# The second part of a token mixer as three one-pass products of high and low parts

### Which function is being tuned?

```python
xn = _rms(x, w_norm_in)                        # x is the layernorm of the tokens
def ema_step(state, xt):
    state = lam * state + (1.0 - lam) * xt
    return (state, state)
_, ys = jax.lax.scan(ema_step, zeros, xh)      # along the 36 tokens of an image
ssm_out = ys.transpose(1, 0, 2, 3).reshape(b, s, d)
...
mixed = ssm_out + (p_medium + p_full)[:, None, None] * slr_out
mixed = mixed.at[:, -1:, :].add(p_full[:, None, None] * arc_ctx)
out = jnp.concatenate([mixed, xn], axis=-1) @ mix_w
out = residual + _rms(out, w_norm_out)
```

### What does the change do?

Part 1 of the mixer takes ssm and mix_ssm as high and low parts and makes three fp32r products for each of its two. ScalarE makes the high parts, GpSimd the low parts. The parts of ssm lie in f_hi and f_lo, those of mix_ssm in the last quarter of wp_hi and wp_lo, which the MLP fills later. In GpSimd's program the low parts stand between other work, and wf_low(3) has moved behind add_residual of group 0.

```diff
@@ -186,6 +186,7 @@
         lam_scan = sb("lam_scan", [P, DF, GT])
         one_minus_lam = sb("one_minus_lam", [P, DF])
         mix_ssm = sb("mix_ssm", [P, DF, D])
+        mix_ssm_hi, mix_ssm_lo = (x[:, 3 * WC:4 * WC].rearrange("p (f n) -> p f n", f=DF) for x in (wp_hi, wp_lo))
         rw2_b = sb("rw2_b", [P, 3, P])
         neg_lam = sb("neg_lam", [P, 1])
 
@@ -255,6 +256,7 @@
         rs2 = sb("rs2", [P, NT])
         cent, yhat = rms, out2
         f_hi, f_lo = sb("f_hi", [P, DF, T], F32R), sb("f_lo", [P, DF, T], F32R)
+        ssm_hi, ssm_lo = f_hi, f_lo
         relu = sb("relu", [P, NBUF, GT])
         square = sb("square", [P, NBUF, GT])
         count, result = xhat, a
@@ -359,7 +361,7 @@
         yt_ready fhi_ready flo_ready fc_ready relu_ready square_ready hidhi_ready hidlo_pool
         hidlo_dve y_ready count_ready result_ready out_sem w1first_in w1first_hi row_zero row_base esum_ready emean_ready
         expand_ready theta_ready buslo_ready meanhi_ready rowlo_ready nm1_ready cent_ready msum_ready var2_ready
-        thr_ready om_ready vet_ready""".split()
+        thr_ready om_ready vet_ready mixshi_ready mixslo_ready ssmhi_ready ssmlo_ready""".split()
         s = {n: sem(n) for n in names}
         pw0_in = [sem(f"pw0_in{k}") for k in range(KP)]
         pw1_in = [sem(f"pw1_in{h}") for h in range(2)]
@@ -529,18 +531,30 @@
                                  hid_hi[:, m, group_span(g)].bitcast(F32),
                                  ALU.subtract).then_inc(s["hidlo_pool"], 1)
 
+            def ssm_low(g, f):
+                pool.wait_ge(s["ssmhi_ready"], g * DF + f + 1)
+                g_.tensor_tensor(ssm_lo[:, f, group_span(g)], ssm[:, f, group_span(g)],
+                                 ssm_hi[:, f, group_span(g)].bitcast(F32), ALU.subtract).then_inc(s["ssmlo_ready"], 1)
+
             for t in TILES_OF[0]:
                 ln_power(t)
-            for t in TILES_OF[1]:
-                ln_power(t)
+            pool.wait_ge(s["mixshi_ready"], 1)
+            g_.tensor_tensor(mix_ssm_lo[:, :, :], mix_ssm[:, :, :], mix_ssm_hi[:, :, :].bitcast(F32),
+                             ALU.subtract).then_inc(s["mixslo_ready"], 1)
+            ln_power(3)
+            for f in range(DF):
+                ssm_low(0, f)
+            ln_power(4)
             wf_low(0)
             wf_low(1)
             wf_low(2)
             for t in TILES_OF[0]:
                 rms_power(t)
-            wf_low(3)
+            for f in range(DF):
+                ssm_low(1, f)
             for t in TILES_OF[0]:
                 add_residual(t)
+            wf_low(3)
             wp_low(0)
             wp_low(1)
             wp_low(2)
@@ -681,6 +695,12 @@
                 e.activation(sqj[0:n, :], cent[0:n, t, :], ACT.Square, scale=float(D) ** -0.5,
                              accum_out=var2[0:n, t:t + 1]).then_inc(s["var2_ready"], 1)
 
+            def ssm_high(g):
+                for f in range(DF):
+                    act.wait_ge(s["ssm_ready"], g * DF + f + 1)
+                    e.activation(ssm_hi[:, f, group_span(g)], ssm[:, f, group_span(g)],
+                                 ACT.Copy).then_inc(s["ssmhi_ready"], 1)
+
             def take_k(g):
                 act.wait_ge(s["qk_ready"], g + 1)
                 e.activation(ks[:, group_span(g)], ps_qk[g][2 * DH:4 * DH, :], ACT.Copy).then_inc(s["k_taken"], 1)
@@ -728,6 +748,8 @@
             for f in range(DF):
                 e.activation(mix_ssm[:, f, :], mix[:, f, :], ACT.Copy,
                              scale=one_minus_lam[:, f:f + 1]).then_inc(s["mixs_ready"], 1)
+            act.wait_ge(s["mixs_ready"], DF)
+            e.activation(mix_ssm_hi[:, :, :], mix_ssm[:, :, :], ACT.Copy).then_inc(s["mixshi_ready"], 1)
             act.wait_ge(s["emean_ready"], 1)
             e.activation(expand_x[:, 0:D], expand, ACT.Identity, bias=emean[:, :]).then_inc(s["expand_ready"], 1)
             e.activation(expand_x[:, D:DX], emean[:, :].to_broadcast([BUS, DX - D]), ACT.Copy,
@@ -746,6 +768,7 @@
 
             e.activation(loaded[:, 0:1], loaded[:, 1:2], ACT.Exp)
             router_hidden(0)
+            ssm_high(0)
             act.wait_ge(s["row_zero"], 3)
             for q in range(P // QUAD):
                 e.activation(image_row[q * QUAD:(q + 1) * QUAD, :], image_row_f, ACT.Copy).then_inc(s["row_base"], 1)
@@ -773,6 +796,7 @@
             squares(2)
             take_q(1)
             take_k(1)
+            ssm_high(1)
             layernorm(1)
             layernorm(2)
             exp_router(1)
@@ -983,15 +1007,18 @@
 
 
                 if part == 1:
-                    pe.wait_ge(s["mixs_ready"], DF)
-                    pe.wait_ge(s["ssm_ready"], DF * (g + 1))
+                    pe.wait_ge(s["mixslo_ready"], 1)
+                    pe.wait_ge(s["ssmlo_ready"], DF * (g + 1))
                 for t in tiles or TILES_OF[g]:
                     _, t0, n = TILES[t]
                     for k in range(DF):
-                        left, right = (xT, mix[:, DF + k, :]) if part == 0 else (ssm, mix_ssm[:, k, :])
-                        mm(ps_o(t)[0:n, :], left[:, k, t0:t0 + n], right,
-                           start=(part == 0 and k == 0 and O_AT[t][1] == 0), stop=False,
-                           skip_group_check=True)
+                        if part == 0:
+                            mm(ps_o(t)[0:n, :], xT[:, k, t0:t0 + n], mix[:, DF + k, :],
+                               start=(k == 0 and O_AT[t][1] == 0), stop=False, skip_group_check=True)
+                        else:
+                            for left, right in ((ssm_hi, mix_ssm_lo), (ssm_lo, mix_ssm_hi), (ssm_hi, mix_ssm_hi)):
+                                mm(ps_o(t)[0:n, :], left[:, k, t0:t0 + n], right[:, k, :],
+                                   start=False, stop=False, skip_group_check=True)
 
             def mixer_end(g):
                 pe.wait_ge(s["c_taken"], g + 1)
```

### Where does the old version spend its time?

One profiled execution on the slowest core, in us unless ns is written; L12 is line 12 of the kernel. 1 busy time (PEld: TensorE's weight loads), 2 busy tenths in 40 slices (PEclk: granted clock), 3 DMA queues, 4 the chain that ended last, 5 costly groups with the idle time before them and its releaser, 6 DMA issues.

```text
span 87.5 us, 1796 instructions
## 1 busy us (share of the span) xinstructions
PE 79.7 (91%) x590; PEld 68.4 (78%) x590; DVE 66.3 (76%) x208; ACT 53.2 (61%) x140; POOL 45.8 (52%) x94
## 2 busy tenths in 40 slices
PE   3999999999999999997999898999899999999900
PEld 1388997985999778866998686899799799999800
DVE  0167939848999979979746999548919999999890
ACT  2659577687976685567552996699626717960000
POOL 7978999730033008949975504976981500761000
PEclk9999999999999999999999999999999999999998
DMA  1999995794000000000000000000000020100211
GB/s 23 337 330 390 416 435 105 296 423 187 7 0 4 4 0 7 0 0 0 0 0 0 7 0 0 0 0 0 0 0 7 4 56 0 51 6 7 56 51 51
DMA packets 2934, 7.13 MB, mean 82 GB/s; under 512 B 449, under 2 KB 1389, under 8 KB 2669
## 3 DMA queue, kind: packets, MB, share of 16 engines
q1 hardware_dynamic: 2517, 6.78, 21.5%
q10 hardware_dynamic: 408, 0.24, 1.0%
HBM read 6.43 MB, written 0.59 MB: 80 GB/s over the span
## 4 chain that ended last, share of the span: by engine, by line
PE 65%; DVE 21%; issue 6%; ACT 3%; POOL 2%; DVEq 0%; ACTq 0%; POOLq 0%
PE bank L992 7%; PE bank L882 5%; PE bank L857 4%; PE bank L837 4%; PE bank L849 4%; PE bank L863 4%; PE bank L1065 3%; PE bank L1066 3%; PE bank L1071 3%; PE bank L1014 3%; PE bank L905 3%; PE bank L829 3%; PE bank L831 2%; PE bank L830 2%; PE bank L913 2%
## 5 line engine op out<-in xcount | busy, mean ns | idle before, releaser
L528 POOL TENSOR_TENSOR pw_lo<-square,pw_hi 128x360 fp32r<-128x360 f32 (+1 forms) x10 | 8.1, 819 | 9.5 <-DVE square L1456 9.5
L829 PE MATMUL bank<-wp_lo,pw_hi 128*120 128x256 f32 (+1 forms) x40 | 11.4, 286 | 0.0
L831 PE MATMUL bank<-wp_hi,pw_hi 128*120 128x256 f32 (+1 forms) x40 | 11.2, 280 | 0.0
L830 PE MATMUL bank<-wp_hi,pw_lo 128*120 128x256 f32 (+1 forms) x40 | 11.2, 280 | 0.0
L1065 PE MATMUL bank<-f_hi,wf_lo 128*128 128x360 f32 (+1 forms) x32 | 9.8, 318 | 0.3 <-issue 0.3
L1066 PE MATMUL bank<-f_hi,wf_hi 128*128 128x360 f32 (+1 forms) x32 | 9.2, 302 | 0.0
L709 ACT ACTIVATE relu<-bank 128x360 f32<-128x360 f32 (+1 forms) x16 | 6.5, 409 | 3.7 <-PE bank L1071 3.7
L479 POOL TENSOR_TENSOR rs<-ve,minus_half 120x2 f32<-120x2 f32 (+1 forms) x5 | 3.5, 702 | 9.5 <-DVE ve L1235 9.5
L515 POOL TENSOR_TENSOR wf_lo<-patches_and_w,wf_hi 128x512 fp32r<-128x512 f32 x4 | 5.3, 1349 | 4.7 <-ACT wf_hi L702 4.7
L714 ACT ACTIVATE pw_hi<-relu 128x360 fp32r<-128x360 f32 (+1 forms) x16 | 7.1, 445 | 0.5
L830 PEld LDWEIGHTS bank<-wp_hi,pw_lo 128*120 128x120 f32 (+1 forms) x40 | 7.1, 178 | 0.0
(11 more groups left out here) (186 smaller groups left out, 231.7 us busy)
## 6 DMA issues: line engine op xcount, KB each, us to landing
patches_and_w<-patches_w_dram SPq DMA_DIRECT2D x5, 308.0 KB, 4.6
patches_and_w<-w_fc_dram SPq DMA_DIRECT2D x1, 1024.0 KB, 5.0
patches_and_w<-w_proj_dram SPq DMA_DIRECT2D x1, 1024.0 KB, 7.4
pack_c<-pack_c_dram SPq DMA_DIRECT2D x1, 832.0 KB, 8.4
patches_and_w<-patches_dram SPq DMA_DIRECT2D x2, 324.0 KB, 6.0
pack_b<-pack_b_dram SPq DMA_DIRECT2D x1, 513.5 KB, 7.0
pack_a<-pack_a_dram SPq DMA_DIRECT2D x1, 384.0 KB, 6.1
out_dram<-a SPq DMA_DIRECT2D x3, 120.0 KB
```

Source lines behind the costliest of these rows:

```text
L528: g_.tensor_tensor(hid_lo[:, m, group_span(g)], square[:, i % NBUF, 0:G_TOKENS[g]], hid_hi[:, m, group_span(g)].bitcast(F32), ALU.subtract ...
L829: mm(out, left[0], right[1], start=start, stop=False)
L830: mm(out, left[1], right[0], start=False, stop=False)
L831: return mm(out, left[0], right[0], start=False, stop=stop)
```

### How fast was the old version?

| | |
|---|---|
| median of 3 runs | 89.37 us (89.36 to 95.72) |
| the profiled execution's own time | 89.25 us |
| its span | 87.5 us |
| PE, PEld busy | 79.7 us (91%), 68.4 us (78%) |
| DVE busy | 66.3 us (76%) |
| ACT busy | 53.2 us (61%) |
| POOL busy | 45.8 us (52%) |
| granted TensorE clock | 0.995 |

### What did the forecast say?

Not bound by TensorE alone: VectorE and GpSimd from 31 to 40 us, TensorE only from about 49 us. The terms -0.35 + 0.45 + 0.5 gave +0.6 us, so 90.0 us, range 88.8 to 91.4.

### What happened to the run time?

Run time went up by 1.8%.

| | before | after |
|---|---|---|
| time at the full granted clock | 89.37 us | 90.77 to 91.14 us |
| ratio of the comparison | | 1.0179, interval 1.0129 to 1.0229 |
| profiled execution: time, span | 89.25, 87.5 us | 93.68, 91.9 us |
| instructions on PE, ACT, POOL | 590, 140, 94 | 600, 145, 99 |

The change cost 1.6 us (1.79% of 89.37); the interval lies on both sides of 2%, so the kernel is slower, and whether by more than 2% is open. The profiled execution of after had a granted TensorE clock of 0.66 over the stretch from 40 to 50 us, that is, much of it at 1.2 instead of 2.4 GHz, which makes it longer than the times above; so its TensorE rows are read here only up to 42 us, and later stretches from the experiments.

What follows compares the result with a forecast made beforehand.

Steps and rivals of the forecast that it cites:

- Six one-pass products take 0.72 us a tile instead of 1.03 us: Part 1 of the mixer: six one-pass products replace four full-precision instructions, saving 0.3 us a tile, 1.6 us for five.
- Group 0's saving is lost behind rden: Router logits of group 1 wait for rden, which stood until 37.12 us, so group 0's 0.9 us should be lost.
- Group 1 gains 0.35 us: Group 1's first tile comes ahead of the spread of bus row and counts, -0.35 us; its second hides behind VectorE's centring.
- TensorE nearly without a gap only from about 49 us: The chain of waits was said to run over TensorE nearly gapless only in the MLP, from about 49 us.
- GpSimd as part of the chain from 31 to 40 us: Between 31 and 40 us the chain of waits was said to run over VectorE and GpSimd.
- Group 1's ScalarE copies delay the layernorms and cost 0.5 us: Two 0.33 us copies push group 1's layernorms from 39.93 to 40.6 us, delaying the add at 40.62 us: about +0.5 us.
- Group 0's low parts delay tiles 3 and 4 by 0.45 us: Low parts of 0.95 us each fall at 26 to 28 us on VectorE's small operations of tiles 3 and 4.
- the strongest way to slower: Weight's subtraction at 18.2 us holds nm of tile 2 to its end: 1.2 us more, time 91.2 us; outside the sum.
- two-input work: From rden's hold until 37.12 us: VectorE's two-input SBUF work evidently waits for a GpSimd subtraction; rden normally takes 0.15 us.

### Why was the prediction wrong?

The kernel became 1.79% slower, 1.6 us; 90.0 us, 0.6 us slower, was forecast. The main cause is that GpSimd's new subtractions stood beside VectorE's tiny nm instructions (a negated mean times a factor, two numbers a token) of tiles 2 and 3 and held them to their end: 1.24 us instead of 0.23, and 1.37 instead of 0.22. With ScalarE's copies kept and the subtractions gone, both were short and the stretch from nm of tile 1 to group 1's attention scores took 22.54 us, as before (22.55); with all subtractions kept and the old products it took 1.49 us more.

- **Six one-pass products take 0.72 us a tile instead of 1.03 us.** The 0.72 us is right. The saving is mis-sized: the 1.03 us reach to the end of the last instruction, which overlaps the next work. From start to start the four old instructions took 0.86 us, so a tile saves about 0.15 us and not 0.3, all five about 0.8 and not 1.6.
- **Group 0's saving is lost behind rden, the router's denominator of group 1.** Right. It was held 1.16 us, as before (1.17), TensorE's wait behind it grew from none that shows to 0.57 us, and with all subtractions kept the stretch took 24.04 us with the old products and 24.09 us with the new ones.
- **Group 1 gains 0.35 us, from its first tile alone, while its second hides behind VectorE's centring.** The size came out by luck. From the scores to the MLP's first copy the kernel with ScalarE's copies and old products took 8.08 us, with the new products in group 1 7.68 us, 0.40 us less. But both tiles counted, with 0.16 and 0.15 us, as the chain of waits ran over TensorE there, already before the change; the other 0.08 us came from a VectorE instruction that a GpSimd add released earlier. The forecast had TensorE nearly without a gap only from about 49 us, but in the kernel before TensorE alone makes the chain from 40.12 to 47.64 us. It also named GpSimd as part of the chain from 31 to 40 us, where VectorE makes it up to 37.6 us, and then TensorE and ScalarE.
- **Group 1's ScalarE copies delay the layernorms and cost 0.5 us.** Right: 0.53 us with the copies alone in the trace (8.08 against 7.55 us), 0.54 us in the time.
- **Group 0's low parts delay tiles 3 and 4 by 0.45 us.** Mis-sized: 0.77 us, and only nm of tile 3 was held. It was held 1.15 us extra, through the rest of the first subtraction and all of the second, while nm of tile 4 took its usual 0.22 us, only later, behind it. The forecast had the length of a subtraction right (0.95 us) and gave no working for the 0.45.
- **nm of tile 2.** The failed step. This hold was described with its instruction and moment, but as the strongest way to slower, beside the sum, where it counted for nothing, though the kernel before already showed rden held in just that way. The forecast took rden for two-input work; it reads one tensor and adds a constant, a TENSOR_SCALAR as nm is, so its row spoke for nm directly. The hold came, and cost 0.78 us: with GpSimd's start made to wait for nm of tile 2 the stretch fell from 24.09 to 23.31 us, and the kernel stood at 1.0106 instead of 1.0179, 0.65 us. Even so the 1.2 us named for it was too much: the hold was 1.01 us, and about a quarter of that did not reach the scores.

The terms as measured: 0.78 + 0.77 for the two holds, 0.53 for the late layernorms, less 0.40 in group 1, make 1.68 us (the 0.53 and 0.40 us are read in kernels that hold a part of the change, as no trace of the changed kernel covers that stretch at the full clock), against 1.6 to 1.67 us measured in two comparisons.

VectorE and GpSimd holding each other is in the Trainium skill, page "SBUF — State Buffer", section "Who interferes with whom": the pair of SBUF ports that both use is an exclusive lock, kept for the whole instruction, and a tensor_scalar of VectorE can want it. The trace agrees where one subtraction runs (nm ended 0.03 us after it). It shows more where several follow each other: nm of tile 3 let three instruction ends go by when the work was cut in pieces. And it differs beside GpSimd's power instructions of 0.69 us, where nm took its usual 0.23 us; there the measurement decides.

### What carries over to other kernels?

Work moved to a half-idle GpSimd is not free because GpSimd is free: look at which VectorE instructions run beside it in the trace, and count every short one on the chain that has its operands in SBUF as possibly lasting through several GpSimd instructions, not one. Where a row of the kernel before shows such a hold, put it into the sum. Place such work behind a semaphore of the last short instruction; one added wait was worth 0.7 us here. Beside VectorE work that reads PSUM it may stand too, which was not tested alone. And before counting a TensorE saving, take it from start to start, 0.15 us a tile here against 0.3 us by the end of the last instruction, and find the wait behind it: what three of five tiles saved went into a wait that TensorE did not set.

### What did the runs show of the hardware that was not expected?

- A row of subtractions held nm of tile 3 for 1.37 us over two instructions and 1.52 us over pieces of 0.4 us, while in that last kernel nm of tile 2 came through at the first piece's end, 0.41 us. What decides between the two stays open.
- The hold goes by kind of instruction. Beside GpSimd's power instructions (16.55 to 17.90 us in after) VectorE's nm took its usual 0.23 us. Beside GpSimd's wf_lo subtractions VectorE's instructions that read PSUM did not lengthen: two bus_lo of 258 columns took 0.74 us, and two f_lo of 240 columns 0.72 us at 48.07 us in the kernel before, where GpSimd stood still.
- Three tenths of a microsecond decided who was held. In the kernel with the added wait the router's lgd of group 1 was issued 0.16 us after a residual add of GpSimd had started, and took 0.61 us. With the subtractions in pieces, which took 1.54 us for group 1 instead of 1.25 us, the same add started 0.13 us after lgd, lgd took 0.18 us, and the stretch from the scores to the MLP's first copy fell from 7.68 to 7.39 us.
